# First batch of a Mamba and expert kernel: states weighed by GpSimd and summed by TensorE, start reordered

## The edit

For batch 0 only, the multiplication with the C row goes from VectorE to GpSimd, for both halves at once, and the sum over the states goes from GpSimd to TensorE, which multiplies each weighed state with the identity and accumulates in two PSUM banks. VectorE adds the sum to y once. VectorE's scan writes straight to the state's slot in SBUF. The order of VectorE's work in batch 0 is one scan, the drive of the next state, and so on.

At the start, the token weights are loaded to another place and their mean is computed from them directly; the normalisation of the first tokens goes tile by tile; the projections, the softplus and the convolution of batch 0 go half by half; and the later constants are loaded after x has landed. At the end of batch 0, the scales of the hidden units are computed at step 57 of GpSimd's list and no longer behind its last step, with two powers replaced by products, and in batch 1 the normalised rows, low parts and gates of batch 0 are issued earlier (rows still with the first state, but ahead of its weighing). The last weight tensors come two steps earlier (at_tensor spreads them over 50 steps and no longer 52), and the scaled copies one step later.

```diff
-AT_OUT, AT_T2, AT_GATE = (58, 59), (63, 65), 67
+AT_OUT, AT_T2, AT_GATE = (58, 59), (64, 65), 67
-AT_GEXP, AT_WT, AT_B2 = 70, 74, (76, 78)
-AT_GATES, AT_INIT = 74, 80
-POST = 81
+AT_GEXP, AT_WT, AT_B2 = 70, 76, (78, 80)
+AT_GATES, AT_INIT = 76, 82
+POST = 83
 X2_ROWS, X2_LOW, GATE_SUM, GATE_ROWS = 0, 3, 4, 6
+FIRST_ROWS, FIRST_LOW, FIRST_GATE_SUM, FIRST_GATE_ROWS = 0, 1, 3, 4
-TO_TOTAL, TO_HIGH, TO_COPY, TO_LOW = 2, 3, 4, (5, 6)
+TO_TOTAL, TO_HIGH, TO_COPY, TO_LOW = 2, 4, 5, (6, 7)
+AT_BIAS, AT_HIDDEN = 12, 57
-    return 0 if t == 1 else 1 + (t - 2) * 52 // (2 * E - 2)
+    return 0 if t == 1 else 1 + (t - 2) * 50 // (2 * E - 2)
...
+        y_sum = Z[:, :, 0:T]
...
+            def add_state(n):                                   # TensorE
+                pe.wait_ge(S["weighed"], 2 * (n + 1))
+                for h in range(DH):
+                    last = mm(y_sum[:, h, :], ident[:, :], hs[:, n % SL, h, :], start=(n == 0), stop=(n == NS - 1))
+                last.then_inc(S["y_added"], 1)
...
             for t in range(-EARLY, TURN):
+                for n in range(NS):
+                    if t == at_state(n) + 3:
+                        add_state(n)
                 chore(0, t)
                 chore_ahead(1, t)
...
+            def first_projections():                            # ScalarE
+                act.wait_ge(S["bc_psum"], 1)
+                fn(bcx[:, :], C[0:2 * NS, 0:T], ACT.Copy).then_inc(S["bcx_ready"], 1)
+                for h in range(DH):
...
+                    fn(up0[h][:, KC - 1:], V[:, 1 + h, 0:T], ACT.Copy).then_inc(S["u_padded"], 1)
...
+                    fn(dx[:, h, :], Z[:, h, 0:T], ACT.Copy).then_inc(S["dx_ready"], 1)
...
+                    fn(sp_s[:, h, :], sp_s[:, h, :], ACT.Ln, bias=1.0).then_inc(S["sp_first"], 1)
...
+            def first_scan(n, h):                               # VectorE
+                dve.wait_ge(S["driven"], 2 * n + h + 1)
+                dve.wait_ge(S["decay_ready"], 2 * n + h + 1)
+                if n >= SL and h == 0:
+                    dve.wait_ge(S["y_added"], n - SL + 1)
+                v.tensor_tensor_scan(hs[:, n % SL, h, :], decay[:, n % DR, h, :], drv[:, h, :], 0.0, ALU.mult,
+                                     ALU.add).then_inc(S["scan_done"], 1)
+            def first_whole():
+                dve.wait_ge(S["y_start"], 1)
+                dve.wait_ge(S["y_added"], NS)
+                v.tensor_tensor(y[:, :, :], y[:, :, :], y_sum, ALU.add).then_inc(S["y_whole"], 1)
+            def first_batch():
...
+                for n in range(NS):
+                    first_scan(n, 0)
...
+                    first_scan(n, 1)
...
+                    if n < NS - 1:
+                        first_drive(n + 1, 0)
...
+                    if n < NS - 1:
+                        first_drive(n + 1, 1)
...
+                boundary(1)
...
+            def first_weigh(n):                                 # GpSimd
+                pool.wait_ge(S["scan_done"], 2 * (n + 1))
+                pool.wait_ge(row_in[1][n % 2], 16 * (n // 2 + 1))
+                g.tensor_tensor(hs[:, n % SL, :, :], hs[:, n % SL, :, :],
+                                crow[:, n % 2, :].unsqueeze(1).broadcast_to([128, DH, T]),
+                                ALU.mult).then_inc(S["weighed"], 2)
...
-                    if s == at_add(n):
+                    if s == at_add(n) and isinstance(b, int) and b == 0:
+                        first_weigh(n)
+                    elif s == at_add(n):
...
-                pool.wait_ge(S["bias_total"], 1)
-                pool.wait_ge(S["total_ready"], 2 * E)
+                pool.wait_ge(S["scale_done"], 2 * E)
                 for kind in range(2):
-                    step(g.tensor_tensor(i_w[:, kind, :], ssr[:, kind, :], exps[:, 1:2].broadcast_to([128, E]), ALU.pow))
+                    step(g.tensor_tensor(i_w[:, kind, :], ssr[:, kind, :], s_w[:, kind, :], ALU.mult))
...
-            hidden_scales()
...
+                if t == AT_HIDDEN:
+                    hidden_scales()
```

More of the change, by code:

```diff
@@ L207, in build @@
         ones = fa[:, 2 * 2048:2 * 2048 + 128]
+        tokw_raw = fa[:, 2 * 2048 + 128:2 * 2048 + 128 + FK * D].rearrange("p (k n) -> p k n", k=FK)
         h32 = fa[:, 0:HR * T].rearrange("p (r t) -> p r t", r=HR)
@@ L220, in build @@
         o += HR * HW
-        assert o == FA and FA >= 2 * 2048 + 128
+        assert o == FA and FA >= 2 * 2048 + 128 + FK * D
         gcur = sb("gcur", [P, NT, E])
@@ L246, in spare @@
         def spare(b, s):
-            if s < 0:
-                return {AT_BC: C[:, :], AT_DELTA[0]: Z[:, 0, :], AT_DELTA[1]: Z[:, 1, :], AT_U[0]: V[:, 1, :],
-                        AT_U[1]: V[:, 2, :]}[-s]
             return C[:, :]
         totals = [O[:, 0, 0:1], O[:, 1, 0:1]]
-        total_b = Z[:, 1, 0:E]
+        total_b = O[:, 1, 8:8 + E]
+        y_sum = Z[:, :, 0:T]
         def lows_done(eng, upto):
@@ L280, in build @@
             sq_done total_psum total_ready bias_psum bias_total scale_done whi_ready ws_ready wlo_done wlo_vector hscale_ready
-            ab_done dve_passed pool_passed ones_ready""".split()
+            ab_done dve_passed pool_passed ones_ready gamma_done sp_first act_first delta_first y_whole""".split()
         S = {n: sem(n) for n in names}
@@ L296, in build @@
         consts = [(chan_s, chan),
-                  (tokw_s, tok_w.rearrange("(k p) n -> p k n", p=128)),
+                  (tokw_raw, tok_w.rearrange("(k p) n -> p k n", p=128)),
                   (tokb_s, tok_b.unsqueeze(0)),
@@ L368, in _ @@
                         sp.dma_start(place(0, j)[0], x_t[0, j]).then_inc(S["xT_in"], 16)
+                    sp.wait_ge(S["x_in"], 16 * NT)
                 sp.dma_start(dst[tuple(slice(None) for _ in dst.shape)], src).then_inc(
@@ L466, in behind @@
                             pe.wait_ge(S["y_added"], NS * (b + 1))
+                            if isinstance(b, int) and b == 0:
+                                pe.wait_ge(S["y_whole"], 1)
                         for j in tiles:
@@ L599, in _ @@
             for k in range(FK):
-                mm(C[0:P, 0:D], bet_s[:, k:k + 1].broadcast_to([128, P]), tokw_s[:, k, :], start=(k == 0), stop=False)
-            mm(C[0:P, 0:D], one.broadcast_to([1, P]), tokb_s, start=False, stop=True).then_inc(S["beta_psum"], 1)
+                last = mm(C[:, 0:D], gam_s[:, k:k + 1].broadcast_to([128, 128]), tokw_raw[:, k, :], start=(k == 0),
+                          stop=(k == FK - 1))
+            last.then_inc(S["mean_psum"], 1)
+            for k in range(FK):
+                mm(Z[0:P, 0, 0:D], bet_s[:, k:k + 1].broadcast_to([128, P]), tokw_raw[:, k, :], start=(k == 0), stop=False)
+            mm(Z[0:P, 0, 0:D], one.broadcast_to([1, P]), tokb_s, start=False, stop=True).then_inc(S["beta_psum"], 1)
             pe.wait_ge(S["ones_ready"], 1)
             pe.wait_ge(S["tokw_ready"], 1)
[L604 to L608, removed]
             for j in range(NT):
@@ L614, in _ @@
             pe.wait_ge(S["const_in"], N_CONST)
[L615 to L618, removed]
+            pe.wait_ge(S["xT1_ready"], NT)
+            pe.wait_ge(S["tokb_ready"], 1)
+            project_rows(0, C[:, :])
+            for h in range(DH):
+                project(0, "u_psum", 0, h, V[:, 1 + h, :])
+                project(0, "delta_psum", D, h, Z[:, h, :])
+            pe.wait_ge(S["bcx_ready"], 1)
+            pe.wait_ge(S["u_padded"], DH)
+            pe.wait_ge(S["dx_ready"], DH)
             for t in range(-EARLY, TURN):
+                for n in range(NS):
+                    if t == at_state(n) + 3:
+                        add_state(n)
                 chore(0, t)
@@ L624, in _ @@
                         total(n)
-                if t == 2:
+                if t == 3:
+                    pe.wait_ge(S["total_ready"], 2)
                     total_bias()
-                if t == 10:
+                if t == 5:
                     pe.wait_ge(S["bias_total"], 1)
@@ L685, in ahead @@
                 if abs(s) == AT_EXP:
-                    act.wait_ge(S["act_step"], ACT_STEPS * b + 1)
+                    act.wait_ge(S["act_step"], ACT_STEPS * (b - 1) + 1)
                     fn(sp_s[:, :, :], sp_s[:, :, :], ACT.Exp, scale=-1.0).then_inc(S["act_step"], 1)
                 if abs(s) == AT_LN:
-                    act.wait_ge(S["act_step"], ACT_STEPS * b + 2)
+                    act.wait_ge(S["act_step"], ACT_STEPS * (b - 1) + 2)
                     fn(sp_s[:, :, :], sp_s[:, :, :], ACT.Ln, bias=1.0).then_inc(S["sp_ready"], 1)
+            def first_projections():
+                act.wait_ge(S["bc_psum"], 1)
+                fn(bcx[:, :], C[0:2 * NS, 0:T], ACT.Copy).then_inc(S["bcx_ready"], 1)
+                for h in range(DH):
+                    act.wait_ge(S["u_psum"], h + 1)
+                    fn(up0[h][:, KC - 1:], V[:, 1 + h, 0:T], ACT.Copy).then_inc(S["u_padded"], 1)
+                    act.wait_ge(S["delta_psum"], h + 1)
```

(168 more changed lines are left out.)

## The program it belongs to

```python
# x: (8, 750, 256) -> h: (8, 375, 256)
h = relu((layernorm(x.reshape(8, 375, 512)) * gamma + beta) @ W.T + b)

# selective scan over T = 375 steps, 256 channels, 32 states
proj = layernorm(h) @ W_in.T
u, delta, BC = split(proj)
u = causal_conv(u, 4 taps) + conv_b;  delta = softplus(delta)
s[t] = s[t-1] * exp(delta[t] * A) + B[t] * u[t]
y[t] = sum over the 32 states of C[t] * s[t]
h = h + (y + u * D_param) @ W_out.T

# 8 experts, all of them computed, gated by sigmoid > 0.5
x2 = layernorm(h)
h = h + sum_e gate_e * (relu(x2 @ W1[e] + b1[e]) @ W2[e] + b2[e])
```

## Where the time went without the edit

| | before |
|---|---|
| median of 3 runs | 1428.4 us (1427.17 to 1428.59) |
| the profiled execution's own time | 1427.61 us |
| its span | 1425.8 us |
| PE, DVE, ACT, POOL busy share | 85%, 78%, 77%, 77% |
| mean granted clock of TensorE | 0.918 of full speed |

### Its profile

The page is one execution under the profiler, slowest core; times in us unless marked ns, Lnnn a source line. Parts: engine busy times, 40 slices in busy tenths (PEclk is TensorE's granted clock), DMA queues, the critical chain, the costliest instruction groups (busy, mean ns, idle before and its releaser), DMA issues.

```text
span 1425.8 us, 27531 instructions
## 1 busy us (share of the span) xinstructions
PE 1205.3 (85%) x8444; PEld 880.1 (62%) x8444; DVE 1106.2 (78%) x1993; ACT 1091.9 (77%) x2016; POOL 1104.6 (77%) x1070
## 2 busy tenths in 40 slices
PE   5103232999999999999899999999999999999997
PEld 4102121676767666777577776767676677777775
DVE  2888877999899979997989889998999799930000
ACT  1777762888778888887788888887888789966665
POOL 0466674898789878997699879987998789975554
PEclk8555555899999999999999999999999999999999
DMA  8465523433244424432443424332433244400000
GB/s 262 101 213 149 181 69 83 95 95 100 67 117 105 98 50 123 119 89 70 100 116 92 101 67 122 99 99 68 117 105 98 50 107 109 106 7 12 1 1 12
DMA packets 99002, 134.58 MB, mean 94 GB/s; under 512 B 9700, under 2 KB 96167, under 8 KB 98846
## 3 DMA queue, kind: packets, MB, share of 16 engines
q1 hardware_dynamic: 92286, 122.23, 33.6%
q10 hardware_dynamic: 6560, 10.49, 2.2%
HBM read 128.84 MB, written 3.84 MB: 93 GB/s over the span
## 4 chain that ended last, share of the span: by engine, by line
PE 56%; DVE 10%; issue 10%; POOL 10%; ACT 4%; DMA 0%; DVEq 0%; POOLq 0%; ACTq 0%
PE O L567 24%; PE Z L553 23%; POOL y L1213 5%; DVE V L1058 3%; POOL fa L1225 3%; DVE hs L1068 2%; PE C L402 2%; PE C L419 2%; PE C L469 2%; DVE V L1052 1%; POOL fa L1236 1%; PE C L476 1%; ACT fa L757 1%; ACT decay L736 1%; DVE xh L1014 1%
## 5 line engine op out<-in xcount | busy, mean ns | idle before, releaser
L567 PE MATMUL O<-w_hi,fa 128*128 128x256 f16 x3072 | 578.0, 273 | 1.0 <-POOL fa L1225 0.9
L1225 POOL TENSOR_TENSOR fa<-fa 128x375 f16<-128x375 f32 x512 | 448.6, 885 | 164.0 <-ACT fa L757 163.9
L1058 DVE TENSOR_TENSOR_SCAN V<-decay,V 128x375 f32<-128x375 f32 x512 | 477.3, 932 | 56.5 <-ACT decay L736 56.1
L1213 POOL TENSOR_TENSOR y<-y,hs 128x750 f32<-128x750 f32 x256 | 422.9, 1652 | 86.6 <-DVE hs L1068 86.1
L755 ACT ACTIVATE fa<-Z,hb_s,zs 128x375 f32<-128x375 f32 x512 | 343.7, 671 | 123.8 <-PE Z L553 122.5
L567 PE MATMUL O<-w_lo,fa 128*128 128x256 f16 x1536 | 419.8, 273 | 0.0
L757 ACT ACTIVATE fa<-Z,hb_s,zs 128x375 f16<-128x375 f32 x512 | 344.5, 673 | 4.0 <-PE O L567 4.0
L567 PEld LDWEIGHTS O<-w_hi,fa 128*128 128x128 f16 x3072 | 301.6, 98 | 65.1 <-POOL fa L1225 5.8
L736 ACT ACTIVATE decay<-dl,chan_s 128x374 f32<-128x374 f32 x512 | 283.7, 613 | 5.4 <-DVE V L1058 4.7
L1052 DVE TENSOR_TENSOR V<-brow,V 128x375 f32<-128x375 f32 x512 | 269.5, 526 | 13.7 <-DMA brow<-bc_kept 13.4
L1068 DVE TENSOR_TENSOR hs<-crow,V 128x375 f32<-128x375 f32 x512 | 274.0, 535 | 1.3 <-POOL y L1213 0.7
(11 more groups left out here) (152 smaller groups left out, 972.8 us busy)
## 6 DMA issues: line engine op xcount, KB each, us to landing
brow<-bc_kept SPq DMA_DIRECT2D x256, 187.5 KB, 3.1
crow<-bc_kept SPq DMA_DIRECT2D x256, 187.5 KB, 3.1
x_tok<-in_x SPq DMA_DIRECT2D x42, 125.0 KB
xu<-in_x_t SPq DMA_DIRECT2D x21, 250.0 KB, 3.4
fa<-in_w ACTq DMA_DIRECT2D x4, 1024.0 KB, 5.4
w_hi<-in_w ACTq DMA_DIRECT2D x3, 1024.0 KB, 7.4
w_lo<-in_w ACTq DMA_DIRECT2D x3, 1024.0 KB, 9.8
out<-fa SPq DMA_DIRECT2D x8, 375.0 KB
```

Of the source, the lines that this page charges most:

```text
L567: last = mm(O[:, b, cols], hp[hq][:, s % HR, t * P:t * P + 128], w2p[wp][:, e, j, :], start=(j == 0 and n == 0 and t != 1), stop=(j == HJ ...
L1058: v.tensor_tensor_scan(drv[:, h, :], decay[:, n % DR, h, :], drv[:, h, :], 0.0, ALU.mult, ALU.add).then_inc(S["scan_done"], 1)
L1213: g.tensor_tensor(y[:, :, :], y[:, :, :], hs[:, n % SL, :, :], ALU.add).then_inc(S["y_added"], 1)
L1225: g.tensor_tensor(hp[1][:, s % HR, 0:T], h32[:, s % HR, :], hp[0][:, s % HR, 0:T], ALU.subtract).then_inc(S["lo_done"], 1)
```

## Measured

The kernel now needs 0.55% more time.

| | before | after |
|---|---|---|
| median | 1428.59 us (5 runs) | 1435.63 us (5 runs, 1434.8 to 1436.68) |
| ratio to before | | 1.0055, 95% interval 1.004 to 1.0069 |
| span of the profiled execution | 1425.8 us | 1434.9 us |
| first scan of batch 0 | 46.57 us | 44.20 us |
| states of batch 0: first scan to the first product of y with W_out | 162.6 us | 184.8 us |

The kernel became slower by half a per cent. The lower four lines are read from the timelines of the two kernels, and they add up: 2.4 us won at the start, 22.2 us lost in the states, 14.7 us won behind them, 3.9 us lost later, 9.1 us in all between the two spans.

A forecast was written before the change was run, and what follows sets the result against it. Experts keep TensorE busy from about 253 us, so only time before counts; ScalarE would bound the states. Gains of 25, 17 and 4 us less 2 make 44; less 2 for expert-phase waits gives 1386 us, between 1364 and 1408.

The forecast's parts named there:

- The time before the first expert is what counts: From about 253 us experts keep TensorE busy to the end, so the change gains only what it saves before.
- The loss of 2 us that I allowed for in the first expert phase: Waits in the first expert phase, after the states, were to take 2 us off the gain of 44 us.
- The start gains 4 us: At the kernel's start, work done half by half should gain 4 us; no profile row supported it.
- The stretch between the states and the first expert gains 17 us: Of 43.8 us between batch 0's states and the first expert's products, earlier scales, rows and low parts save 17 us.
- less 2 for VectorE's addition: After batch 0's states, VectorE's addition of the PSUM sum to y was to cost 2 us.
- The states need about 135 us and not 160: In batch 0's states, VectorE's share falls from 0.84 to about 0.62, ScalarE becomes fullest, and 25 us are gained.
- The way in which it ends slower: In batch 0, waits in GpSimd's and TensorE's lists hold VectorE with four state slots: 1440 us; slower had chance 0.04.
- 1.7 us for a state's two products: TensorE's two float32 products per state were sized at 1.7 us by line L419; TensorE was said to have room.
- my 0.9: In batch 0's states, ScalarE, fullest with 0.76, would hardly pass a busy share of 0.9 in lists of fixed order.
- the 25 us that I forecast: The gain in batch 0's states from taking the weighing off VectorE: 160 us become about 135.

## Afterwards

### Why the prediction was wrong

The main cause, shown: the sums of the states stand in TensorE's list in front of totals, tokens and projections that ScalarE waits for, and each sum waits for GpSimd, whose own list waits for ScalarE. That closes a loop over these three engines, and VectorE's scans come late with ScalarE's decays. With the sums put two steps later in TensorE's list and nothing else changed, the kernel took 1402.97 us and not 1435.63, and while the states of batch 0 run, ScalarE's wait for TensorE fell from 47.2 to 3.1 us and GpSimd's wait for ScalarE from 49.4 to 15.9 us. All of ScalarE's waits there fell from 56.5 to 23.8 us, by 32.7 us, which is the whole gain in time. With the wait taken from the sums altogether, and as many products done on other data, the kernel took 1400.92 us. With the weighing and the sum put back where they were, it took 1413.15 us.

Point by point:

- *The time before the first expert is what counts.* Right: from the first product of an expert's second layer to the end the kernel took 1167.7 us before and 1171.6 us after. The loss of 2 us that I allowed for in the first expert phase was 3.9; its cause was not sought.
- *The start gains 4 us.* It gained 2.4: the first scan began at 44.20 us and not at 46.57.
- *The stretch between the states and the first expert gains 17 us by earlier scales, rows and low parts, less 2 for VectorE's addition.* Near: the stretch gained 14.7. The addition, 0.94 us, falls into the time of the states as it is measured here. How much each of the earlier items brought was not separated. With the weighing and the sum put back where they were, and the start and the order of weights, rows and scales left changed, the kernel took 1413.15 us, 16 us less than before the change.
- *The states need about 135 us and not 160, since VectorE is relieved and ScalarE becomes the fullest engine at 0.9.* This is the step that failed: they took 184.8 us. I went by busy shares and gave TensorE's two products per state no price because it had room. It had room, but its list has an order: an engine that had hardly anything to wait for but ScalarE now waited 80.4 us for GpSimd. Busy shares set the least time that a stage can take; they do not tell whose list is held up.
- *The way in which it ends slower.* I named it at 1440 us, with a chance of 0.04: GpSimd's weighing behind low parts that wait for ScalarE, TensorE's sums behind totals that wait too, and VectorE held by its four slots. The first link was right: 25 of the 32 weighings started 0.8 to 11.7 us after their scan had ended, behind other items of GpSimd's list. The second I had the wrong way round: it is the totals and projections that stand behind the sums. And the end was not VectorE's slots, which never held it; it ran through ScalarE, and the scans waited for decays that stood behind copies of TensorE's results. That 1440 lies near the 1435.63 measured is in part luck.
- *1.7 us for a state's two products.* Mis-sized: 2.87 us in most of the states. The row I took it from counts two records for each float32 product. With half of the products left out the kernel took 1426.17 us, so the length has a part in the loss, but through the loop: with the full length and no wait it took 1400.92 us.

Of the 50 us by which the states missed my 135 us, 32 are the order (152.7 us with the sums two steps later). The other 18 are my 0.9, for which I had no row: there ScalarE is busy 119.0 of 152 us, 0.78. What holds it down there stays open; it waits 9.4 us for GpSimd's scales of the weights, and VectorE waits 14.0 us for the rows of B. That these row loads come late because their queue also waits for GpSimd's weighing is argued from the code and was not tried.

Well placed, the moved weighing and sum are worth 9 us in the states (161.7 to 152.7 us) and 10 us in the whole (1413.15 to 1402.97 us), against the 25 us that I forecast and the 22 us that the change as it stands loses.

The Trainium skill's page Trainium Architecture — The Big Picture, section Inside one NeuronCore, says that the engines have streams of their own and meet only at semaphores. The trace agrees, and shows the other side of it: with a new wait in TensorE's stream, ScalarE's wait for TensorE grew from 6.4 to 47.2 us.

### What to carry to other kernels

An engine with room is no free place for work that waits: ask what stands behind the new wait in that engine's list, and who waits for it. Give a waiting item as late a place as its buffers allow; here two steps were worth 32.7 us, and the trace of the changed kernel showed that the slots had at least 4.8 us to spare. When after a move the engines that were busiest all show lower shares, as VectorE, ScalarE and GpSimd did here, look for a loop in the waits and not for a full engine.

### What was not expected of the hardware

GpSimd's product in place with a row that is repeated for both halves cost no more than its plain addition of 750 elements: 1598 ns against 1659 ns. A float32 product of 128x128 with 128x375 leaves two records on TensorE. The four records of a state's two products took 2.84 to 2.87 us in 23 of the 32 states and 1.44 to 2.54 us in the others. From 189.98 us on they took 2.87 us, behind a wait of 4.67 us, and the granted clock was 0.50, the lower of its two levels (1.2 GHz of 2.4); from 113.60 us on, behind 7.9 us of products without a pause and a wait of 1.59 us, they took 1.54 us, at a granted clock of 1.00.
